# Four places instead of two for the gathered rows of the routed tiles of a mixture-of-experts stage

**Trace summary.** How to read it: one execution, slowest core, us unless ns; L and a number is a source line. 1 busy time by engine, 2 the same in 40 slices (tenths; PEclk the granted TensorE clock), 3 DMA queues, 4 the chain that set the end, 5 groups by cost and what they waited for, 6 DMA issues and landing times.

```text
span 715.9 us, 14461 instructions
## 1 busy us (share of the span) xinstructions
PE 607.4 (85%) x4810; PEld 424.3 (59%) x4810; DVE 517.6 (72%) x1284; ACT 480.0 (67%) x1460; POOL 257.0 (36%) x371
## 2 busy tenths in 40 slices
PE   6738777789788999978899879899948989999993
PEld 3325434455564467556457656645735579999993
DVE  2849999949899997989999788998843514433442
ACT  2559999979997899998789988887833111111110
POOL 0045633113478312148731100010001146666653
PEclk9879999999999999999999978999968999999998
DMA  4479101990001569000048950000000666777620
GB/s 155 99 188 185 31 1 34 190 160 2 1 8 38 104 119 201 8 1 28 26 97 136 231 165 2 30 30 2 1 30 0 221 238 231 254 259 265 225 75 1
DMA packets 48234, 72.93 MB, mean 102 GB/s; under 512 B 6519, under 2 KB 38141, under 8 KB 46336
## 3 DMA queue, kind: packets, MB, share of 16 engines
q1 hardware_dynamic: 42416, 64.52, 35.5%
q0 software_dynamic: 3312, 6.31, 2.6%
q10 hardware_dynamic: 2432, 1.18, 0.8%
HBM read 58.08 MB, written 16.65 MB: 104 GB/s over the span
## 4 chain that ended last, share of the span: by engine, by line
PE 53%; DVE 21%; ACT 12%; issue 6%; DMA 5%; POOL 1%; SPq 1%; POOLq 0%; ACTq 0%; DVEq 0%
PE banks_ps L1203 11%; ACT w_exp L1341 8%; DVE mneg L1541 7%; PE banks_ps L996 5%; PE banks_ps L975 5%; DVE w_exp L1571 4%; PE pv_ps L1012 3%; PE banks_ps L949 3%; PE banks_ps L1214 3%; PE pv_ps L1214 3%; PE banks_ps L1124 3%; PE banks_ps L968 2%; PE banks_ps L1051 2%; PE banks_ps L1088 2%; DVE diff L1571 2%
## 5 line engine op out<-in xcount | busy, mean ns | idle before, releaser
L1341 ACT ACTIVATE w_exp<-banks_ps,mneg 128x256 f32<-128x256 f32 (+3 forms) x512 | 271.0, 575 | 22.0 <-DVE mneg L1541 19.0
L1541 DVE TENSOR_REDUCE mneg<-banks_ps 128x1 f32<-128x384 f32 (+3 forms) x352 | 215.3, 634 | 29.8 <-PE banks_ps L977 28.6
L975 PE MATMUL banks_ps<-w_exp 96*128 96x256 bf16 (+3 forms) x512 | 130.6, 316 | 28.5 <-ACT w_exp L1341 20.3
L1341 ACT ACTIVATION_READ_ACCUMULATOR w_exp<-banks_ps,mneg 128x1 f32 x512 | 127.0, 250 | 0.0
L1571 DVE SCALAR_TENSOR_TENSOR w_exp<-w_exp,ratio 128x128 f32<-128x128 f32 (+3 forms) x172 | 97.2, 591 | 0.4
L975 PEld LDWEIGHTS banks_ps<-w_exp 96*128 96x128 bf16 x512 | 49.4, 103 | 72.2 <-ACT w_exp L1341 36.0
L996 PE MATMUL banks_ps<-ident,w_exp 128*128 128x128 f32 x429 | 71.4, 287 | 22.5 <-DVE w_exp L1571 7.4
L977 PE MATMUL banks_ps<-mask,identb 128*128 128x128 bf16 (+2 forms) x352 | 89.9, 255 | 0.0
L1203 PE MATMUL banks_ps<-tables,w_exp 128*128 128x128 f32 x736 | 85.9, 275 | 0.0
L1203 PEld LDWEIGHTS banks_ps<-tables,w_exp 128*128 128x128 f32 x736 | 84.1, 192 | 0.1
L996 PEld LDWEIGHTS banks_ps<-ident,w_exp 128*128 128x128 f32 x429 | 47.9, 147 | 41.9 <-DVE w_exp L1571 20.3
(11 more groups left out here) (175 smaller groups left out, 1170.5 us busy)
## 6 DMA issues: line engine op xcount, KB each, us to landing
w_exp<-w_up_in SPq DMA_DIRECT2D x23, 1024.0 KB, 5.2
w_exp<-q_parts SPq DMA_DIRECT2D x96, 128.0 KB, 7.2
work<-x_in SPq DMA_DIRECT2D x8, 512.0 KB, 9.0
w_exp<-w_down_in SPq DMA_DIRECT2D x8, 512.0 KB, 10.2
q_parts<-w_exp SPq DMA_DIRECT2D x6, 512.0 KB, 4.8
w_exp<-k_parts SPq DMA_DIRECT2D x18, 128.0 KB, 4.2
gated_rows<-work SPq DMA_DIRECT2D x4, 512.0 KB, 6.9
x2s_rows<-x SPq DMA_DIRECT2D x4, 512.0 KB, 8.7
```

Of the source, the lines that this page charges most:

```text
L975: nc.tensor.matmul(o[:, n], q_stack[0:KROWS, qt, (2 * g + s) * 4 + r + n, :], k_stack[0:KROWS, b % 2, 2 * g + s, 0:qt + 1, :], start=(n == ...
L1341: ins = nc.scalar.activation(probs[:, K % NPROB, s, n * w:(n + 1) * w], here[:, n * w:(n + 1) * w], ACT.Exp, bias=mneg[:, (2 * K + s) % 6, ...
L1541: nc.vector.tensor_reduce(out=mneg[:, (2 * K + s) % 6, 0:heads], in_=bank_of("bank", b, 2 * k + s)[:, 0:heads * w].rearrange("p (r k) -> p ...
```

**Old kernel.**

| | before |
|---|---|
| median of 3 runs | 714.77 us (712.8 to 715.72) |
| the profiled execution's own time | 717.7 us |
| its span in the trace | 715.9 us |
| TensorE busy | 607.4 us (85%) |
| VectorE / ScalarE / GpSimd busy | 517.6 / 480.0 / 257.0 us |
| mean of the DMA engines over the span | 102 GB/s |

**Task.**

```python
x = _layernorm(x + attention(x))
router_logits = x @ router_w.T                       # 2048 tokens, 8 experts
topk_vals, topk_ids = jax.lax.top_k(router_logits, 1)
xs = x * _sigmoid(topk_vals)                         # gated rows
for e in range(8):                                   # the rows whose expert is e
    h = _silu_mul(xs @ w_gate_up[e])                 # 256 -> 2 x 512 -> 512
    routed += where(ids == e, h @ w_down[e], 0)      # 512 -> 256
shared = _silu_mul(x @ shared_gate_up) @ shared_down
return _layernorm(x + routed + shared)
```

**Modification.** The gathered rows get four places. Two are the former ones, and two are the first two rows of `xres`. There are four semaphores in place of two. The gathers of tiles 0 to 3 wait for no turned tile, and that of a later tile i waits until tile i - 4 is turned, where it waited for tile i - 2. The order of instructions on GpSimd is as it was.

```diff
@@ -522,7 +522,7 @@
 
         theirs = Place(work)
         theirs.at = 6144
-        xe = theirs.take(2 * D).rearrange("p (u d) -> p u d", u=2)
+        xe = [theirs.take(D) for _ in range(2)] + [xres[:, i] for i in range(2)]
         xs = theirs.take(2 * D).rearrange("p (u d) -> p u d", u=2)
         ys = theirs.take(2 * D).rearrange("p (u d) -> p u d", u=2)
         yo = theirs.take(2 * D).rearrange("p (u d) -> p u d", u=2)
@@ -673,7 +673,7 @@
         rows_ready = sem("rows_ready")
         x2s_done = sem("x2s_done")
         x2s_stored = sem("x2s_stored")
-        x_gathered = [sem(f"x_gathered{i}") for i in range(2)]
+        x_gathered = [sem(f"x_gathered{i}") for i in range(4)]
         s_gathered = [sem(f"s_gathered{i}") for i in range(2)]
         routed_var = sem("routed_var")
         routed_rstd = sem("routed_rstd")
@@ -1178,11 +1178,11 @@
 
             def turn_tile(i):
 
-                pe.wait_ge(x_gathered[i % 2], (i // 2 + 1) * 16)
+                pe.wait_ge(x_gathered[i % 4], (i // 4 + 1) * 16)
                 if i > 0:
                     pe.wait_ge(turned_done, i)
                 for ch in range(DC):
-                    last = nc.tensor.transpose(s_ps[:, 0, ch * P:(ch + 1) * P], xe[:, i % 2, ch * P:(ch + 1) * P], ident[:])
+                    last = nc.tensor.transpose(s_ps[:, 0, ch * P:(ch + 1) * P], xe[i % 4][:, ch * P:(ch + 1) * P], ident[:])
                 last.then_inc(turned, 1)
 
             def owner_of(i):
@@ -1483,11 +1483,11 @@
 
             def gather_x(i):
 
-                if i >= 2:
-                    pool.wait_ge(turned, i - 1)
-                nc.gpsimd.indirect_dma_start(out=xe[:, i % 2], out_offset=None, in_=gated_rows.rearrange("b t d -> (b t) d"),
+                if i >= 4:
+                    pool.wait_ge(turned, i - 3)
+                nc.gpsimd.indirect_dma_start(out=xe[i % 4], out_offset=None, in_=gated_rows.rearrange("b t d -> (b t) d"),
                                              in_offset=bass.IndirectOffsetOnAxis(ap=rows_of[:, i:i + 1], axis=0),
-                                             bounds_check=NTOK * P - 1, oob_is_err=False).then_inc(x_gathered[i % 2], 16)
+                                             bounds_check=NTOK * P - 1, oob_is_err=False).then_inc(x_gathered[i % 4], 16)
 
             def gather_s(i):
 
```

**After the run.**

| | before | after |
|---|---|---|
| median | 714.69 us (712.8 to 715.72, 8 runs) | 711.41 us (709.75 to 712.9, 8 runs) |
| span of the profiled execution | 715.9 us | 709.8 us |
| first transposes of the routed stage begin | 575.11 us | 570.43 us |
| last scatter begins | 708.92 us | 702.80 us |
| between the two | 133.81 us | 132.37 us |

A forecast was written before the change was run, and what follows sets the result against it. The prediction took TensorE to bound the kernel where the change acts. From 714.77 us it removed the 1.2 us wait for tile 2's gather and added nothing, giving 713.6 us, range 711.9 to 715.4.

The forecast's parts named there:

- Where the change acts: Routed stage: TensorE has no gap from the third tile on, so only the stage's start can gain.
- the gathers of the x + shared rows: GpSimd's gathers issued from 578.90 us: they move forward a little and aren't awaited.
- What the wait is worth: TensorE's 1.21 us wait before turning tile 2 falls away, taking 1.2 us off the time.
- That the gather takes about 5 us: Tile 2's gather, issued at 576.29 us: its rows come about 5 us later; issued near 565.6, it lands near 571.
- The range: Whole kernel time: 711.9 to 715.4 us around 713.6, with chance 0.91 of staying within 0.5%.
- The base: Whole kernel time before the change, 714.77 us, from which the sum takes 1.2 us.
- The strongest way to the other side: Two gathers issued between 565 and 568 us collide with the last shared tiles' work; 3 us of delay gives 716.6 us.

**Why the prediction got the place right and the size of the measured change wrong.**

**The main cause.** GpSimd no longer holds back the gather of the third tile until the first tile is turned. TensorE's only wait for a gather, 1.21 us ahead of the third tile, is gone, and the routed stage is 1.44 us shorter: 133.81 to 132.37 us from its first transposes to its last scatter. With the old waits put back into the changed kernel, its four places and four semaphores kept, the stage took 133.90 us and the wait was back, at 1.31 us. With only the third tile's gather freed it took 132.37 us. So this one gather is all of it, and the free gather of the fourth tile gives nothing. With these waits the fourth place isn't needed either, since the fourth tile's gather goes out only when two tiles are turned; a kernel with three places wasn't run.

| kernel (one profile each) | stage begins | stage takes | wait for the gather |
|---|---|---|---|
| before | 575.11 | 133.81 | 1.21 |
| before, again | 572.65 | 133.87 | 1.27 |
| before, two more unused semaphores | 571.07 | 134.09 | 1.50 |
| changed, old waits | 569.75 | 133.90 | 1.31 |
| changed | 570.43 | 132.37 | none |
| changed, again | 574.91 | 132.36 | none |
| changed, only the third tile's gather free | 570.17 | 132.37 | none |

The wait decides how long the stage takes: four kernels with it lie between 133.81 and 134.09, three without it between 132.36 and 132.37. Less its wait, the stage takes 132.59 to 132.60 us in all four with it, 0.23 us more than without. When the stage begins goes by neither.

**Where the change acts: right.** The prediction said that TensorE bounds the routed stage and has no gap from the third tile on, so that only the start of the stage can gain. After the change the distance from the second block of up matmuls to the next turn is 5.31 us, before it 5.30, and from that second block to the last scatter 127.37 and 127.38 us. The prediction also said that the gathers of the x + shared rows move forward a little and aren't awaited. The first of them now goes out 3.69 us behind the first transposes (574.12), before 3.79 (578.90), held by the store of these rows; TensorE waits for none.

**What the wait is worth: 1.2 us predicted, 1.44 measured in the stage.** This term of the sum was too small. The prediction took only the recorded idle time. Two small overlaps come with it. Behind the wait, the second block of up matmuls began 0.28 us after the turn (581.54 - 581.26), without it 0.21 (575.43 - 575.22). And without the wait the turn begins at 575.22, 0.16 us before the modelled end of the block ahead of it (571.64 + 3.74 = 575.38). 1.21 + 0.07 + 0.16 = 1.44, and the last two are the 0.23 us of the table. The weight loads show the same: in the kernel before their row had been idle for 1.40 us when the turn's first load began, and after the change it was at work at 575.11, before the block's end:

```profile
581.26 0.20 PEld L1185 LDWEIGHTS banks_ps<-ident,work 128*128 128x128 f32 x2 [1.40 <-DMA work<-gated_rows,rows_of]
```

```profile
575.11 0.25 PEld L1185 LDWEIGHTS banks_ps<-ident,work 128*128 128x128 f32 x2
```

The page "TensorE: Matmul & The Clock Gate" of the Trainium skill, in the section "Step-by-step: what each phase is for", says that TensorE can pull a weight load ahead of matmuls in flight; the trace agrees, with a load that starts 0.27 us before the modelled end of the matmuls ahead.

**That the gather takes about 5 us: right.** In the kernel before it was issued at 576.29 us and used at 581.26, 4.97 us later; the same gather was used after 5.04, 5.27 and 5.07 us in the three other kernels with the wait, and their waits (1.27, 1.50, 1.31 us) grow with it. By the page "DMA: Bandwidth & Descriptors" of the Trainium skill, section "Anatomy of one DMA — SWDGE (gpsimd) path", a DMA takes 2.0 us and its bytes over 436 GB/s; for 128 rows of 1 KB that would be an estimated 2.3 us. The trace has 3.0 us as the median of the 23 gathers and 4.9 for the one that mattered, so the measurement decides: by the page's figure the rows would have come before the first block of up matmuls ended, and no wait would have been there to remove. This gather is no exception at the start of the stage: the first five took 6.3, 5.6, 4.9, 3.8 and 5.5 us to land, those issued between 600 and 650 us 2.8 to 3.8. What makes the early ones slow wasn't tried. From 575 to 585 us the DMA engines moved 290 GB/s, from 595 to 695 us 226.

**The range: the step that failed.** The prediction took 1.2 us off the 714.77 us of three runs and forecast 713.6 us, between 711.9 and 715.4. In this sum the code ahead of the routed stage stands at no difference, and the range leaves 1.7 us for its scatter. The measured median was 711.41 us, 3.3 us lower than before, more than twice the stage's gain, though with a ratio of 0.996 still within the 0.5% that the prediction called likeliest. The base held (714.69 us in eight runs), and the wait's term was short by only 0.24 us; what failed is the room left for the untouched code. In the seven profiles it took from 569.75 to 575.11 us, 5.4 us apart, with no order by kernel, and the kernel before varied from 711.48 to 717.78 us in 35 runs, twice the width that three runs had shown (712.8 to 715.72).

How low the first eight runs of the changed kernel came out looks like luck. Measured again, it had 713.46 us and a ratio of 0.998 (0.9959 to 1.0001), which is the 1.44 us of the stage in 714.5. The means of its two measurements, 711.32 us (8 runs) and 713.13 us (12 runs), are 1.8 us apart with nothing changed, more than the change is worth. But the interval of the first comparison ends at 0.9979, just short of 0.998, so the scatter inside one job doesn't quite cover it, and what made these eight runs short stays open. All runs of the three jobs together, 96 of kernels with the wait and 32 of kernels without it, have means of 714.07 and 712.61 us: 1.45 us apart, give or take 0.69 (1.96 standard errors, from standard deviations of 1.62 and 1.74 us, as if all runs were independent). Without the first comparison, which raised the question, it is 1.00 us, give or take 0.78. Both agree with the stage's figure and are too wide to fix it; the traces carry it.

**The rival, that something else of the changed program shortens the attention stages: not borne out.** This rival came up with the result and would have to give the 1.9 us that the stage does not. It asked for a ratio of 0.9973 with two more semaphores alone, and this was 1.0002 (0.998 to 1.0023); it asked for 0.9954 with the changed kernel again, and this was 0.998 (0.9959 to 1.0001). With the old waits put back the ratio was 0.9993 (0.9972 to 1.0013), which excludes neither. A small part of the first 3.3 us could still be of that kind; no run shows it.

**The strongest way to the other side: not seen.** The prediction named a collision of the two early gathers with the last shared-expert tiles. From the second gather's issue to the first transposes it took 575.11 - 564.32 = 10.79 us before and 570.43 - 559.62 = 10.81 us after, with both early gathers in between (560.93 and 562.23 us). In the other five profiles, two of them with one or both of the early gathers, it took 10.79 or 10.80 us. So they cost 0.02 us at most.

**What to carry to other kernels.**

When a tile's gather stands in one queue behind a wait for a consumer, look at the first round, where the pipeline is still empty: there the wait can be on the path, even if no later round shows it. Letting that gather go early is worth that one wait and the overlaps that come back with it, here 1.21 us recorded and 1.44 gained; gathers freed beyond it give nothing when the bounding engine already has no gap. And a change worth 0.2% is measured in the stage that it touches, between two marks in the trace (here 132.36 to 132.37 against 133.81 to 134.09 us), while over a hundred runs of a whole time that varies by 6 us gave it only to within 0.7 us.

**What the runs showed of the hardware that was not expected.**

The start of the routed stage moved by up to 5.4 us between the seven profiles, the larger part in one place, around the loads between batches. SyncE's queue issues the load of the residual x of the first batch near 139 us and that of the second near 261 us. Between these two marks the seven profiles took 121.2 to 124.3 us, whatever the kernel; what lies before the first mark differs by up to 1.8 us, what lies behind the second by up to 1.4. The two profiles of the changed kernel are 4.48 us apart, 2.76 of them in this stretch; the two of the kernel before are 2.46 us apart, only 0.74 of them there. Line 776 loads x for the projections, four times; the slowest of its loads landed after 10.0 us in the kernel before (stretch of 124.29 us), 9.3 in the changed kernel again (124.10), 9.0 in the kernel before again (123.55), and 8.2 to 8.5 in the four others (121.21 to 121.73). In the first three the slowest is the load issued near 139 us. The query on that line, and then TensorE's waits from 125 to 200 us, kernel before:

```profile
  PE banks_ps L945: 7.5, 2
...
DMA to landing us min/median/max: 4.1/7.0/10.0
```

```profile
PE banks_ps L996 <- DMA w_exp<-q_parts: 2.5, 1, 2.5
PE banks_ps L945 <- DMA work<-x_in: 2.0, 1, 2.0
```

and the query on the line in the changed kernel with the old waits, which did the stretch in 121.37 us:

```profile
  PE banks_ps L945: 5.4, 1
...
DMA to landing us min/median/max: 4.1/6.7/8.4
```

In the first, TensorE waited twice for x, 5.5 us at the very start, which every profile has (5.4 to 5.7), and 2.0 us near 140; in the second only at the start. The waits for q's loads and x near 140 us came to 4.5 us in the kernel before, 3.2 in the changed kernel again, 1.4 in the kernel before again, 1.2 with more semaphores, and none in the three others. The stage began at 575.11, 574.91, 572.65, 571.07 and 569.75 to 570.43 us in the same order, though the time between the two marks doesn't shorten by as much as the waits do (from 4.5 to 1.4 us of waits it loses 0.74). This is an order seen in seven profiles, not a cause taken away and put back; why the same loads land late in some executions stays open.
